# A graph network's second layer: a batch's one-hots times the edge attributes, by one VectorE instruction or by two

## The chip, the cores and the metric

The program runs on 1 core of one Trainium2 chip. Each core has five engines that run side by side and meet through semaphores: TensorE (PE in the profile, its weight loads PEld), VectorE (DVE), ScalarE (ACT), GpSimd (POOL) and SyncE (SP). The metric is the device time of one execution in microseconds; from several runs the median is told.

## The reference, cut to what matters

Two layers of a graph network over 6,250 nodes and 200,000 edges; each layer's result is added to its input and normalised. The change is in the second layer (`_L1_gnn_ref`), whose edges each have 16 scalars, 4 harmonics and a source and a target node:

```python
h = silu(edge_scalars @ Wfc1/4);  w = h @ Wfc2/8          # 192 weights of an edge
e0, e1 = f0[edge_src], f1[edge_src]                       # the source node's features: 64 and 32 x 3
sh0, sh1 = edge_attr_sh[:, :1], edge_attr_sh[:, 1:4]      # the edge's 4 harmonics
mid0 = w0 * e0 * sh0;                mid1 = w3 * (e1 . sh1) / sqrt(3)
mid2 = w1 * e0 * sh1;                mid3 = w2 * e1 * sh0
smean(v) = segment_sum(v, edge_dst) / count               # mean over the edges of a target node
conv = smean(...) @ Wl2_s, Wl2_v;    out = sc + alpha * conv
```

The 200,000 edges are sorted by target, so that a run of edges adds to few neighbouring nodes.

## The kernel before, in words

The first layer takes the span up to about 3164 us; the rest is the second layer, the block that begins with `s_meet` and whose tiles have the prefix `q_`. (Further on stands another form of this layer for edges that are out of order, which these inputs don't enter.)

The edges come in tiles of 128, one edge per partition. Four tiles are a **quad**, two quads a **batch** (`QUAD` 4, `BATCH` 8), and there are 1568 / 8 = 196 batches, four to a round of the loop (`AHEAD` 4, 49 rounds).

The harmonics are not multiplied into the messages. A message is only weights times gathered features (`prod`). The sum over the edges of a target node is a matrix product with a one-hot matrix, and the harmonics sit in that matrix: for each edge, four rows of 32 columns, a row for each harmonic, which hold the harmonic at the edge's target among 32 nodes and zero elsewhere. This is `onehot_sh`, 8 x 4 x 32 = 1024 numbers in each partition for a batch. VectorE makes it in `onehots` (L2937): L2941 compares the numbers 0 to 31 with the edges' targets (`onehot`, 256 numbers), L2946 adds the one-hots of a quad (for the counts), and L2948 multiplies the one-hots, each repeated four times, with the harmonics `a4`, each repeated 32 times.

The engines share the work in this way:
- **TensorE** goes in steps, two to a batch, one for each quad (`step`, L3196). A step sums an earlier quad's messages (`node_sums`: 32 products at L3172 and one at L3175), then makes a quad's edge weights (`edge_weights`, L3159, 8 products); the first step of a batch also makes the next batch's hidden layer (L3149), and in later steps of a round come the products for a finished node tile (L3180 to L3194). The step ends by raising `s_step`. `node_sums` of a batch's first quad is in the second step of the batch that follows, that of its second quad one step later; it waits for the batch's `s_oh`.
- **VectorE** goes through a batch in a written order (`iteration`, L3018). First `scalars` (L2957), a transpose of the edge scalars two batches ahead. Then for each quad: wait for TensorE's step (`stepped`), read two slot numbers into registers (L2973), add a quad's sums to two running slots (`add`, L2980, twice), wait for the quad's gathered rows and multiply them with the weights (`message`, L2965 and L2967, twice each). After both quads, `onehots` for the batch that follows. In a round's second batch come `clear` (L2986) and `normalise` (L3012, L3016), in its fourth `finish` (L2991 to L3008), all for a finished node tile of an earlier round.
- **GpSimd** gathers the source nodes' rows with indirect DMAs, four for each quad (`gather`, L2918), into a ring of eight quads. A gather waits until the ring's place is free (`s_msg`) and for a step that lies three back.
- **SP** loads the scalars (L2845) and the harmonics (L2850) four batches ahead; the second waits until `onehots` has used the place (`s_oh`). In the same queue stand a node tile's load of the base (L2854) and the store of the result (L2858).
- **ScalarE** applies silu, writes the gathers' indices, and copies sums out.

An instruction of VectorE waits only where a `wait_ge` stands ahead of it; between L2948 and what follows it in program order there is none on its result.

Of the kernel before, what the change touches and what calls it, by code (L numbers as in the profile page):

```python
# [8 lines left out]
ALU = mybir.AluOpType  # L9
# [3 lines left out]
P = 128  # L13
# [32 lines left out]
QUAD = 4  # L46
# [541 lines left out]
def gnn_kernel(nc, A, out, scratch):  # L588
# [14 lines left out]
    with outer:  # L603
# [39 lines left out]
        with nc.cleanup_on_exit(), ExitStack() as ctx:  # L643
            sb, ps = sb_in(ctx), ps_in(ctx)

            def sem(n):
                return nc.alloc_semaphore(name=n)
# [328 lines left out]
            with ExitStack() as main:  # L976
# [41 lines left out]
                h = 2.0 ** -0.5  # L1018
# [1739 lines left out]
        with ExitStack() as sems, nc.Block() as block:  # L2758
            with ExitStack() as ctx:
                sb, ps, sem = sb_in(ctx, "q_"), ps_in(ctx, "q_"), sem_in(sems, "q_")  # L2760
                AHEAD, BATCH = 4, 2 * QUAD
# [16 lines left out]
                a4 = sb("a4", [P, AHEAD, 2, QUAD * 4])  # L2778
# [3 lines left out]
                onehot_sh = sb("onehot_sh", [P, AHEAD, BATCH, 4, 32])  # L2782
# [34 lines left out]
                s_index, s_hot, s_hsum, s_oh = sem("index"), sem("hot"), sem("hsum"), sem("oh")  # L2817
# [110 lines left out]
                def _(dve):  # L2928
# [8 lines left out]
                    def onehots(t, h):  # L2937
                        k = t * AHEAD + h
                        dve.sem_inc(s_begun, 1)
                        oh = onehot[:, h, :, :]  # L2940
                        nc.vector.tensor_tensor(oh, numbers.unsqueeze(1).broadcast_to([P, BATCH, 32]),  # L2941
                                                dst_q[:, bass.ds(k * 2, 2), :].rearrange("p j v -> p (j v)").unsqueeze(2).broadcast_to([P, BATCH, 32]),
                                                ALU.is_equal).then_inc(s_hot, 1)
                        dve.wait_ge(s_hot, k + 1)
                        with nc.allow_low_precision("sums of four zeros and ones are exact"):
                            nc.vector.tensor_reduce(hot_sum[:, h, :, :], oh.rearrange("p (g v) m -> p g m v", v=QUAD), AX.X, ALU.add).then_inc(s_hsum, 1)  # L2946
                        dve.wait_ge(s_a4[h], (t + 1) * 16)
                        nc.vector.tensor_tensor(onehot_sh[:, h, :, :, :], oh.unsqueeze(2).broadcast_to([P, BATCH, 4, 32]),  # L2948
                                                a4[:, h, :, :].rearrange("p g (v c) -> p (g v) c", c=4).unsqueeze(3).broadcast_to([P, BATCH, 4, 32]),
                                                ALU.mult).then_inc(s_oh, 1)  # L2950

                    def scalars(t, h):
                        k = t * AHEAD + h
# [64 lines left out]
                    def iteration(t, tile=None, before=None, last=False):  # L3018
                        for h in range(AHEAD):
                            k = t * AHEAD + h  # L3020
                            if not (last and h >= AHEAD - 2):
                                scalars(t + (h + 2) // AHEAD, (h + 2) % AHEAD)
                            for g in range(2):
                                j = k * 2 + g
                                stepped(dve, j)
                                if not isinstance(j, int) or j >= LATE:
                                    add(j - LATE, 1 - g)
                                message(t, h, g)
                            if not (last and h == AHEAD - 1):
                                onehots(t + (h + 1) // AHEAD, (h + 1) % AHEAD)  # L3030
                            if h == 1 and tile is not None:
                                clear(tile)
                            if h == 1 and before is not None:
                                normalise(before)
                            if h == 3 and tile is not None:
                                finish(tile)

                    scalars(0, 0)
                    scalars(0, 1)
                    onehots(0, 0)  # L3040
                    dve.wait_ge(s_w, WEIGHTS)
                    nc.vector.tensor_tensor(wl2[:, :, :], wl2[:, :, :], factor2[:, :].unsqueeze(2).broadcast_to([P, 6, OUT]), ALU.mult).then_inc(s_scaled, 1)
# [332 lines left out]
```

## Time and profile before

| | us |
|---|---|
| median of 3 runs | 5876.28 |
| lowest and highest run | 5861.08, 5876.89 |
| profiled execution: device time | 5866.5 |
| profiled execution: span | 5864.9 |
| granted clock of TensorE, mean share of full speed | 0.793 |

| engine | busy us | share of the span | instructions |
|---|---|---|---|
| PE | 4237.8 | 72% | 32221 |
| PEld | 3196.1 | 54% | 32221 |
| DVE | 4042.5 | 69% | 7610 |
| ACT | 1179.9 | 20% | 3380 |
| POOL | 3186.6 | 54% | 3256 |

Busy time is the time in which an engine executes; waits on semaphores and reads of registers don't count. The chain of waits follows the work that ended last back to what released it, so that a share of it is time which the end depended on. "Issue" in it is time in which the engine waited for nothing that the profile shows; "DVEq" is VectorE's sequencer, which reads registers and waits, while the engine behind it may still be working off earlier instructions. A line number with an L is a line of the kernel.

### The profile page before, as it was taken

To read this page: it belongs to the slowest core of one execution; us is meant where nothing else is said; L and a number is where in the kernel's file an instruction comes from. 1 tells how busy PE (TensorE), PEld (TensorE's weight loads), DVE (VectorE), ACT (ScalarE), POOL (GpSimd) and SP (SyncE) were. 2 spreads that over 40 slices of the span, in tenths; PEclk is the share of its full clock that TensorE was granted. 3 is DMA by queue.
4 is the path that set the end of the run, shared out by engine and by line. 5 is a ranking of instruction groups with operands and counts; after the bars stand their busy time and mean duration, and the time that the engine had idled before them with its cause. 6 is when DMAs were issued, how large, how long until landed. Compare 5 with 4: busy or idle time off the path is not lost. (4 is left out here: it accounts for less than half of the span.)

```text
span 5864.9 us, 110231 instructions
## 1 busy us (share of the span) xinstructions
PE 4237.8 (72%) x32221; PEld 3196.1 (54%) x32221; DVE 4042.5 (69%) x7610; ACT 1179.9 (20%) x3380; POOL 3186.6 (54%) x3256
## 2 busy tenths in 40 slices
PE   4777777677777777769997667676666666766766
PEld 3555555555555555569996444444444444444444
DVE  8988888888888886558874555555555555555554
ACT  1332222232323232310003011111111111111111
POOL 0566666666666666640004655555555555555553
PEclk7787877787777777779998877777787777777777
DMA  5333333334333334359973222222222222222221
GB/s 157 92 101 100 101 100 100 100 100 101 99 101 100 99 98 104 93 168 303 303 242 90 59 59 56 59 58 57 56 57 56 57 57 59 58 58 57 59 57 41
DMA packets 585264, 567.67 MB, mean 97 GB/s; under 512 B 180293, under 2 KB 473638, under 8 KB 584854
## 3 DMA queue, kind: packets, MB, share of 16 engines
q0 software_dynamic: 150528, 258.71, 16.3%
q1 hardware_dynamic: 401238, 230.91, 16.0%
q10 hardware_dynamic: 33408, 76.99, 4.1%
q8 instruction: 40, 0.66, 0.1%
q14 instruction: 50, 0.41, 0.0%
HBM read 407.78 MB, written 158.52 MB: 97 GB/s over the span
## 5 line engine op out<-in xcount | busy, mean ns | idle before, releaser
L2918 POOL DMA_INDIRECT q_fg<-f,q_index x1568 | 1543.3, 984 | 1115.9 <-issue 469.0
L1062 POOL DMA_INDIRECT messages<-stage,place x1568 | 1575.9, 1005 | 863.7 <-issue 454.9
L1362 PE MATMUL ps_m<-by_attr,turned 128*128 128x160 f32 x6272 | 1164.0, 339 | 270.2 <-issue 264.2
L1362 PEld LDWEIGHTS ps_m<-by_attr,turned 128*128 128x128 f32 x6272 | 1053.3, 216 | 414.1 <-issue 401.9
L3172 PE MATMUL q_ps_m<-q_prod,q_onehot_sh 128*32 128x160 f32 x12544 | 807.9, 367 | 415.7 <-DVE q_sums L2980 207.5
L2980 DVE SCALAR_TENSOR_TENSOR q_sums<-q_ps_m,split_q,q_sums 128x161 f32 x784 | 301.9, 385 | 1104.2 <-issue 955.1
L3159 PE MATMUL q_ps_w<-q_wfc,q_hidden 64*128 64x192 f32 x3136 | 630.1, 432 | 305.7 <-issue 284.0
L3172 PEld LDWEIGHTS q_ps_m<-q_prod,q_onehot_sh 128*32 128x32 f32 x12544 | 476.7, 131 | 663.2 <-issue 373.0
L1149 DVE STREAM_TRANSPOSE turned<-masked 128x2048 f32<-128x2048 f32 x196 | 453.0, 2311 | 311.7 <-remote 224.2
L3159 PEld LDWEIGHTS q_ps_w<-q_wfc,q_hidden 64*128 64x128 f32 x3136 | 390.7, 236 | 463.2 <-issue 424.2
L1330 PE MATMUL ps_y<-w_xy,xt 32*128 32x256 f32 (+3 forms) x1176 | 438.0, 629 | 212.6 <-ACT xz L1247 139.5
L1155 DVE STREAM_TRANSPOSE by_attr<-by_node 128x2048 f32<-128x2048 f32 (+1 forms) x294 | 548.0, 1916 | 14.2 <-issue 12.0
L1142 DVE SCALAR_TENSOR_TENSOR masked<-rel_t,quarter,nat 128x512 f32<-128x512 f32 (+1 forms) x784 | 536.8, 747 | 20.3 <-issue 16.1
L1276 ACT COPY stage<-ps_m 128x320 f32<-128x320 f32 x784 | 314.8, 440 | 964.6 <-remote 562.5
L1934 PE MATMUL ps_g<-rows_in,local 128*128 128x161 f32 x3328 | 458.2, 300 | 22.1 <-DVE local L1890 22.1
L1934 PEld LDWEIGHTS ps_g<-rows_in,local 128*128 128x128 f32 x3328 | 458.0, 190 | 22.8 <-DVE local L1890 22.8
L1250 ACT ACTIVATE by_node<-ps_y 128x256 f32<-128x256 f32 (+1 forms) x980 | 376.9, 497 | 432.3 <-remote 183.0
L2967 DVE TENSOR_TENSOR q_prod<-q_ps_w,q_fg 128x384 f32<-128x384 f32 x784 | 396.8, 548 | 0.0
L1330 PEld LDWEIGHTS ps_y<-w_xy,xt 32*128 32x128 f32 (+1 forms) x1176 | 145.3, 214 | 432.2 <-issue 267.7
L3065 ACT ACTIVATE q_hidden<-q_ps_u 128x256 f32<-128x256 f32 x392 | 129.0, 381 | 997.0 <-PE q_ps_u L3149 564.7
L2965 DVE TENSOR_TENSOR q_prod<-q_ps_w,q_fg 128x256 f32<-128x256 f32 x784 | 292.1, 414 | 4.2 <-PE q_ps_u L3149 4.2
L1890 DVE TENSOR_TENSOR local<-iota,rows_in 128x512 f32<-128x512 f32 x416 | 284.9, 685 | 13.5 <-issue 7.6
(263 smaller groups left out, 3887.8 us busy)
## 6 DMA issues: line engine op xcount, KB each, us to landing
nat<-in_edge_attr SPq DMA_DIRECT2D x392, 256.0 KB
rows_in<-messages ACTq DMA_DIRECT2D x208, 324.0 KB, 3.5
rows_in<-messages SPq DMA_DIRECT2D x208, 324.0 KB, 3.4
messages<-stage,place POOLq DMA_INDIRECT x1568
q_fg<-f,q_index POOLq DMA_INDIRECT x1568
q_a<-in_edge_attr SPq DMA_DIRECT2D x196, 64.0 KB
messages<-zeros SPq DMA_DIRECT2D x25, 324.0 KB, 3.1
xw<-in_x SPq DMA_DIRECT2D x98, 80.0 KB
```

What stands on the lines that cost most here:

```text
L1062: nc.gpsimd.indirect_dma_start(out=msgs, out_offset=bass.IndirectOffsetOnAxis(ap=place[:, r, k:k + 1], axis=0), in_=stage[:, r, k, :], in_ ...
L1142: last = nc.vector.scalar_tensor_tensor(masked[:, part * MASK_TILES * 4:(part + 1) * MASK_TILES * 4, :], at.unsqueeze(2).broadcast_to([P, ...
L1149: nc.vector.transpose(turned[:, r, half, :], masked[:, :, :].rearrange("p t w -> p (t w)")).then_inc(s_turn, 1)
L1155: nc.vector.transpose(by_attr[:, r, :, c, :].rearrange("p k c h -> p c k h"), by_node[:, r, c, :]).then_inc(s_attr, 1)
L1250: nc.scalar.activation(by_node[:, r, c, b], bank[:, at:at + size].rearrange("p (b c) -> p c b", b=8), ACT.Copy, scale=factor).then_inc(s_e ...
L1330: return nc.tensor.matmul(bank[:, at:at + cols.stop - cols.start], source[rows, :], weights[rows, cols], start=True, stop=True, tile_posit ...
L1362: last = nc.tensor.matmul(ps_m[g % BANKS][:, k % 2 * D0:k % 2 * D0 + D0], turned[:, r, half, k * P:(k + 1) * P], by_attr[:, r, k, :, half] ...
L1934: last = nc.tensor.matmul(ps_g[u % BANKSZ][:, 0:W1_], local[:, u % RINGZ, j, :], rows_in[:, u % RINGZ, j, 0:W1_], start=(j == 0), stop=(j ...
L2918: nc.gpsimd.indirect_dma_start(out=fg[:, i, place_of(v), :], out_offset=None, in_=f_tab, in_offset=bass.IndirectOffsetOnAxis(ap=index[:, i ...
L2967: last = nc.vector.tensor_tensor(prod[:, h % 2, at, part, NS:D0].rearrange("p v (i u) -> p v i u", u=NV), w[:, :, c:c + NV].unsqueeze(2).b ...
L3159: last = nc.tensor.matmul(ps_w[:, g, half, b, 0:192], hidden[rows, par, 2 * g + b, :], wfc2[rows, :], start=True, stop=True, tile_position ...
L3172: nc.tensor.matmul(ps_m[strip, g, 0:D0], oh_sh[:, strip], prod[:, h % 2, g * QUAD + place_of(v), 1 if c < 3 else 0, :], start=(v == 0), st ...
```

## The change

L2948 multiplied the whole batch at once. It becomes a loop over the two quads: each instruction takes four of the eight tiles, 4 x 4 x 32 = 512 numbers per partition. The operands and what is computed are the same. The semaphore `s_oh` is raised by the second of the two.

```diff
                         dve.wait_ge(s_a4[h], (t + 1) * 16)
-                        nc.vector.tensor_tensor(onehot_sh[:, h, :, :, :], oh.unsqueeze(2).broadcast_to([P, BATCH, 4, 32]),
-                                                a4[:, h, :, :].rearrange("p g (v c) -> p (g v) c", c=4).unsqueeze(3).broadcast_to([P, BATCH, 4, 32]),
-                                                ALU.mult).then_inc(s_oh, 1)
+                        attr = a4[:, h, :, :].rearrange("p g (v c) -> p (g v) c", c=4)
+                        for g in range(BATCH // QUAD):
+                            at = slice(g * QUAD, (g + 1) * QUAD)
+                            last = nc.vector.tensor_tensor(onehot_sh[:, h, at, :, :], oh[:, at, :].unsqueeze(2).broadcast_to([P, QUAD, 4, 32]),
+                                                           attr[:, at, :].unsqueeze(3).broadcast_to([P, QUAD, 4, 32]), ALU.mult)
+                        last.then_inc(s_oh, 1)
```

## Rows read from the trace of the kernel before

**Rows 1.** Busy us of each engine (instructions) in the second layer's stretch.
```profile
core 0: us, PE busy (x) PEld busy (x) DVE busy (x) ACT busy (x) POOL busy (x), PEclk, DMA share, GB/s
3164.00:5865.00 2701.00, 1835.66 (x18816) 1291.90 (x18816) 1503.90 (x3632) 384.00 (x1021) 1543.32 (x1568) 0.76 0.24 57
```
**Rows 2.** Waits of VectorE, 3164 to 5865: us in total, times, longest.
```profile
DVE q_sums L2980 <- issue: 955.1, 425, 9.2
...
DVE q_prod L2965 <- PE q_ps_u L3149: 4.2, 1, 4.2
```
**Rows 3.** Chain of waits: by line from 3300 to 5700; the page's, by engine.
```profile
by line: issue 25.5%; PE q_ps_w L3159 12.9%; DVEq L2973 10.5%; PE q_ps_m L3172 9.8%; DVE q_prod L2967 5.5%; another core or an unknown queue 5.2%; DVE q_sums L2980 5.1%; DVE q_prod L2965 4.4%; PE q_ps_u L3149 3.3%; DVE q_onehot_sh L2948 3.2
...
PE 16%; issue 11%; DVE 10%; DVEq 6%; another core or an unknown queue 2%; ACT 0%; ACTq 0%
```
**Rows 4.** VectorE's instruction groups, 3164 to 5865: busy us, mean ns, idle before.
```profile
L2967 DVE TENSOR_TENSOR q_prod<-q_ps_w,q_fg 128x384 f32<-128x384 f32 x784 | 396.8, 548 | 0.0
...
L2965 DVE TENSOR_TENSOR q_prod<-q_ps_w,q_fg 128x256 f32<-128x256 f32 x784 | 292.1, 414 | 4.2 <-PE q_ps_u L3149 4.2
L2948 DVE TENSOR_TENSOR q_onehot_sh<-q_onehot,q_a 128x1024 f32<-128x1024 bf16 x196 | 238.1, 1215 | 0.0
...
L2941 DVE TENSOR_TENSOR q_onehot<-iota,dst_q 128x256 bf16<-128x256 f32 x196 | 81.8, 417 | 0.0
```
**Rows 5.** Chain in order of time: first and last of 88 pieces naming L2948.
```profile
3227.02 0.06 DVE q_onehot_sh L2948
...
3227.11 0.30 DVEq L2973
...
5785.48 1.21 DVE q_onehot_sh L2948
5786.69 0.07 DVE q_gate L2991
```
**Rows 6.** Line 1890, first layer: ns of one, least/median/most.
```profile
L1890 DVE TENSOR_TENSOR local<-iota,rows_in x416: 683/685/694, 2585.5 to 3040.5; 128x512 f32<-128x512 f32 x139
```
**Rows 7.** VectorE in order of time: start us, us for all of the entry.
```profile
4220.50 1.01 DVE L2967 TENSOR_TENSOR q_prod<-q_ps_w,q_fg 128x384 f32<-128x384 f32 x2
4221.43 0.47 DVE L2941 TENSOR_TENSOR q_onehot<-iota,dst_q 128x256 bf16<-128x256 f32 x1
...
4222.43 1.22 DVE L2948 TENSOR_TENSOR q_onehot_sh<-q_onehot,q_a 128x1024 f32<-128x1024 bf16 x1
4223.56 0.30 DVE L2957 STREAM_TRANSPOSE q_scal_t<-q_a 128x128 f32<-128x128 f32 x1
...
4236.91 1.21 DVE L2948 TENSOR_TENSOR q_onehot_sh<-q_onehot,q_a 128x1024 f32<-128x1024 bf16 x1
...
5480.88 1.22 DVE L2948 TENSOR_TENSOR q_onehot_sh<-q_onehot,q_a 128x1024 f32<-128x1024 bf16 x1
```
**Rows 8.** GpSimd in order of time; ahead of it, its group from 3164 to 5865.
```profile
L2918 POOL DMA_INDIRECT q_fg<-f,q_index x1568 | 1543.3, 984 | 1115.9 <-issue 469.0 <-remote 241.6 <-PE q_ps_u L3149 170.4
...
3208.69 1.82 POOL L2918 DMA_INDIRECT q_fg<-f,q_index  x1 [0.30 <-issue]
...
4221.44 0.95 POOL L2918 DMA_INDIRECT q_fg<-f,q_index  x1 [0.30 <-issue]
...
4237.50 1.44 POOL L2918 DMA_INDIRECT q_fg<-f,q_index  x1 [0.30 <-issue]
4239.24 0.94 POOL L2918 DMA_INDIRECT q_fg<-f,q_index  x1 [0.30 <-issue]
...
5481.05 1.86 POOL L2918 DMA_INDIRECT q_fg<-f,q_index  x1 [0.30 <-issue]
...
5697.59 1.81 POOL L2918 DMA_INDIRECT q_fg<-f,q_index  x1 [0.30 <-issue]
```
**Rows 9.** Who waits for L2948: engines' waits, and SP's queue.
```profile
  PE q_ps_w L3159: 7.9, 8
...
SPq L2850 <- DVE q_onehot_sh L2948: 1089.8, 94, 14.9
```

## The prediction

> **What bounds the kernel now.** I read the busy times of the second layer's stretch first. From 3164 to 5865 us, 2701 us in all, the matrix engine (PE) is busy 1836, GpSimd (POOL) 1543 and VectorE (DVE) 1504 [rows 1]. No engine is full, so the stretch is set by a hand-over between engines. The waits of VectorE, second, say which one: nearly all of its idle time, 955 us in 425 waits, stands ahead of the running sums of L2980, with the label "issue" [rows 2]. That is the place where VectorE waits for TensorE's step and reads two slot numbers into registers. Ahead of L2965, where it waits for the gathered rows, it idled once, for 4.2 us: the gathers are in time. The chain of waits, third, taken from 3300 to 5700 us, confirms this: TensorE's two products have 12.9% and 9.8%, VectorE's own instructions some 4 to 5% each, and the instruction that is changed, L2948, has 3.2%; in the page's chain by engine, over the whole span, GpSimd has no share at all [rows 3].
>
> That last share is the base of the sum. 3.2% of 2400 us is 76.8 us; over the whole 2701 us it makes 86.4 us, and by 1.215 us for one instruction [rows 4] this is 71 of the 196. So VectorE's work at this place is on the path in 71 batches. In the other 125 it ends before the step that VectorE waits for next. Both kinds are seen in the pieces of the chain: in the first of 88 pieces that name L2948 it holds the path for 0.06 us and the register reads of the next sum carry it on, in the last it holds the path for its whole 1.21 us [rows 5].
>
> **The change part by part.** Removed: per batch one multiplication over 1024 elements per partition, 1215 ns [rows 4]. Added: two over 512. No 512-element form of it stands in this stretch. The nearest row is the same operation, a tensor by tensor with both inputs in SBUF, over 512 elements in the first layer: 683 to 694, median 685 ns [rows 6]. A line through L2965 and L2967 (256 elements at 414 ns, 384 at 548) [rows 4] gives 548 + 128 x 1.047 = 682 ns. I take 685.
>
> Two instructions in a row overlap at their ends: a pair of L2967 takes 1.01 us where twice 548 would be 1.096, and L2957 begins 1.13 us after a L2948 of 1.22 [rows 7]. That is 0.085 us each time. The pair therefore takes 2 x 685 - 85 = 1285 ns in place of 1215, or 70 ns more per batch.
>
> Bounds of the 70 ns: a price under zero is excluded, because the time per element rises as these instructions get shorter (1.19 ns at 1024, 1.34 at 512, 1.43 at 384 in L2967, 1.62 at 256). Zero is the lower end. The upper end has no overlap, 2 x 685 - 1215 = 155 ns, and a second half that meets a gather: a L2941 that ran together with a gather's start took 0.47 us against 0.42 [rows 4, 7, 8], which adds some 50 ns, 205 in all. I take 70, from the row of a pair.
>
> Where it falls: 71 batches x 70 ns = 5.0 us on the path. In the other 125 it lies in VectorE's wait ahead of L2980 and costs nothing; if that cover were gone, all 196 would pay, 13.7 us. At the upper price these are 14.6 and 40.2 us.
>
> What else hangs on the instruction: the semaphore of the products (s_oh) comes 70 ns later, since only the second half raises it. TensorE first uses a batch's products in the second step of the batch that follows it, over a batch after they are made, and in the whole stretch it was named as waiting for L2948 for 7.9 us in 8 cases [rows 9]. SP's loads of the four edge attributes wait for the same count, 94 times and 1090 us in all [rows 9], but what they load is for four batches on, and behind them in SP's queue stand loads of the same distance and the node tile's store and load. A batch lasts 2701 / 196 = 13.8 us, so 70 ns reach nobody there. No wait is added. Nothing is moved past a queue.
>
> **GpSimd and the SBUF port.** A gather that GpSimd starts while L2948 runs is held. One that began 0.59 us after a L2948 took 1.44 us, one at 0.17 us took 1.86, where others take 0.94 [rows 8]: both ended 2.03 us after L2948 began, some 0.81 after it ended. A gather therefore asks for something at about 0.13 us of its time that L2948 has until its end. Between two halves it may come free. In the changed kernel a gather that starts at 0.59 asks at 0.72, inside the second half (0.60 to 1.285), and should take 1.51 us; one that starts at 0.17 asks at 0.30 and should be let go at the first half's end. There are 13 of the second kind, from 3208 to 5697 us (first and last in [rows 8]). Gains here are worth nothing as long as VectorE does not wait for the rows.
> The Trainium skill, "SBUF — State Buffer", section "Who interferes with whom", explains the hold: a VectorE instruction with two SBUF inputs and a GpSimd instruction that reads SBUF share a port pair, whichever starts first has it for its whole length, and the other fully blocks. By that rule a gather that got in between the halves would hold the second half to its own end; this is the second rival below. The L2941 that lost only 0.05 us to a gather beside it speaks against so long a hold.
>
> **The sum.** The profiled execution took 5866.5 us (5864.9 of span and 1.6 around it); 5866.5 + 5.0 = 5871.5. The median of the runs is 5876.3, 9.8 above that execution, so for a median I forecast 5876.3 + 5.0 = 5881 us. What this measurement can tell from no change is about 0.3%, 17.6 us; the runs of one and the same kernel lie 15.8 us apart.
>
> **Rivals.**
> Hidden: the lateness is taken up by TensorE's own stalls ("issue" gaps are a quarter of the chain [rows 3]), and the time stays 5876. For it: the path changes hands between engines several times in a batch. Against it: in the last piece of [rows 5] and those like it VectorE runs straight on into the next sum, with nothing to absorb 70 ns.
> The port goes to GpSimd between the halves (slower): the waiting gather takes it at the end of the first half, and the second half waits for the gather's remaining 0.81 us. If this happened in all 71 batches on the path it would be 71 x 0.81 = 57.5 us, 5881 + 57 = 5938; it decides the sign from (17.6 - 5.0) / 0.81 = 16 such batches on. For it: GpSimd starts a gather during or shortly ahead of nearly every L2948, as in the rows shown. Against it: only 13 gathers ask before 0.60, which is 10.5 us if every one of them counted, and the L2941 with 0.47.
> Gathers come sooner (faster): held gathers cost GpSimd 1543.3 - 1568 x 0.945 = 62 us [rows 8]; if the rows were what the steps wait for and half of the holding went, 31 us would be saved, 5876 + 5 - 31 = 5850. Against it: VectorE's single wait of 4.2 us for them [rows 2].
> The full price (205 ns in all 196 batches, 40 us) would need both bounds at once; it is in the range's upper part only.
>
> **How the numbers follow.** My forecast, +5 us: 0.58, with a range of its own from 5868 to 5892 (zero to 13.7 us, and the scatter of a median). Hidden: 0.16. The port taken: 0.12. Gathers sooner: 0.08. A shift of the hand-over that none of these describes: 0.06, of it 0.04 slower and 0.02 faster. Faster by over 0.3%: 0.08 + 0.02 = 0.10. Slower: 0.12 + 0.04 = 0.16. Within: 0.58 + 0.16 = 0.74. The range for 8 in 10 runs from 5860, under which only the gathers' case lies (the lowest run of the unchanged kernel was 5861), to 5900, which holds the on-path sum at the upper price, 5876 + 14.6, and some scatter.
>
> **What the changed profile would show.** L2948 with 392 instructions of 512 elements at 680 to 690 ns; the second begun 0.60 us after the first, the next instruction 1.20 us after the first; a share of the chain near 3.2% x 1285 / 1215 = 3.4%; the wait ahead of L2980 down by up to 125 x 0.07 = 9 us; no wait of note ahead of L2965; gathers of 1.86 us gone, those of 1.44 now about 1.5. The forecast is wrong if the second half begins later than 0.7 us after the first in many batches (the port), if the 512-element form takes over 750 ns, or if the waits ahead of L2980 shrink by tens of microseconds.

## The result and the profile after

The changed kernel takes 5916.7 us (median of 10 runs, 5908.5 to 5930.5) against 5875.3 for the kernel before (10 runs, 5859.4 to 5876.9). The ratio is 1.0079, with a 95% interval from 1.0068 to 1.0090: 0.8% slower, some 41 to 46 us. The forecast was 5881 with a range up to 5900, "within 0.3%". It missed.

The instruction groups of the second layer after the change, in the form of [rows 4] and of the first line of [rows 8] (busy us, mean ns | idle before it):

```profile
L2918 POOL DMA_INDIRECT q_fg<-f,q_index x1568 | 1505.0, 960 | 1190.8 <-issue 487.1 <-remote 230.7 <-PE q_ps_u L3152 179.5
L2951 DVE TENSOR_TENSOR q_onehot_sh<-q_onehot,q_a 128x512 f32<-128x512 bf16 x392 | 253.3, 687 | 0.0
L2968 DVE TENSOR_TENSOR q_prod<-q_ps_w,q_fg 128x256 f32<-128x256 f32 x784 | 292.0, 414 | 4.8 <-PE q_ps_u L3152 4.2 <-issue 0.5
L3162 PE MATMUL q_ps_w<-q_wfc,q_hidden 64*128 64x192 f32 x3136 | 627.6, 436 | 359.3 <-issue 345.8 <-DVE q_prod L2970 9.4 <-ACT q_hidden L3068 2.1
```

The line of TensorE's edge weights in the kernel before, which the prediction did not read (L3159, now L3162), from the same view:

```profile
L3159 PE MATMUL q_ps_w<-q_wfc,q_hidden 64*128 64x192 f32 x3136 | 630.1, 432 | 305.7 <-issue 284.0 <-DVE q_prod L2967 9.3 <-DVE q_onehot_sh L2948 7.9
```

Three things are to be seen. The pair of halves costs VectorE what was forecast, 687 ns each. VectorE still does not wait for the rows (4.8 us against 4.2). But the gathers have got shorter, 960 ns in the mean against 984 in [rows 8], and TensorE stands idle ahead of its edge-weight products for 54 us more, all of it "issue": time in which no semaphore of another engine holds it. Taken over all of TensorE's lines in this layer, "issue" goes from 597 to 670 us. What is added are long gaps: 465 of over 0.7 us, 510 us in all, where the kernel before has 344 with 369 us. The waits of VectorE, in the view of [rows 2], show the same time from the other side; it stands where it stood, ahead of the running sums, which wait for TensorE's step:

```profile
DVE q_sums L2983 <- issue: 998.2, 440, 12.3
```

How the gathers got shorter shows in two places of the changed kernel in order of time, first VectorE (an entry of two is the pair), then GpSimd:

```profile
4283.01 1.29 DVE L2951 TENSOR_TENSOR q_onehot_sh<-q_onehot,q_a 128x512 f32<-128x512 bf16 x2
4284.21 0.31 DVE L2960 STREAM_TRANSPOSE q_scal_t<-q_a 128x128 f32<-128x128 f32 x1
...
4323.15 1.31 DVE L2951 TENSOR_TENSOR q_onehot_sh<-q_onehot,q_a 128x512 f32<-128x512 bf16 x2
4324.39 0.62 DVE L2989 COPY q_sums<-q_zero 128x644 f32 x1
```
```profile
4283.67 1.44 POOL L2918 DMA_INDIRECT q_fg<-f,q_index  x1 [0.30 <-issue]
...
4323.74 0.95 POOL L2918 DMA_INDIRECT q_fg<-f,q_index  x1 [0.30 <-issue]
```

The gather that begins 0.66 us after the pair is held as in [rows 8]: it ends 2.10 us after the pair's start. The one that begins at 0.59 us falls into the seam between the halves and takes 0.95 us, as if nothing ran beside it. The second half pays little for that: the next instruction begins 1.24 us after the pair's start and not 1.20, 0.04 us. In the kernel before 106 gathers begin under L2948, 62 of them at 0.58 to 0.60 us, so the seam at 0.60 us lies just where they come.

### The profile page after: what moved, and what is told of

It reads as the page before. It is cut to its first block and busy times, and to the rows that moved or that the text cites. A ratio compares the mean times of both kernels' runs of the same rounds, so it can differ in the third digit from the quotient of the medians.

```text
span 5909.9 us, 110427 instructions
## 1 busy us (share of the span) xinstructions
PE 4252.0 (72%) x32221; PEld 3210.3 (54%) x32221; DVE 4062.1 (69%) x7806; ACT 1178.5 (20%) x3380; POOL 3146.5 (53%) x3256
## 5 line engine op out<-in xcount | busy, mean ns | idle before, releaser
L2918 POOL DMA_INDIRECT q_fg<-f,q_index x1568 | 1505.0, 960 | 1190.8 <-issue 487.1
L3162 PE MATMUL q_ps_w<-q_wfc,q_hidden 64*128 64x192 f32 x3136 | 627.6, 436 | 359.3 <-issue 345.8
L3162 PEld LDWEIGHTS q_ps_w<-q_wfc,q_hidden 64*128 64x128 f32 x3136 | 396.7, 239 | 524.5 <-issue 489.1
```

The source lines that it names most:

```text
L2918: nc.gpsimd.indirect_dma_start(out=fg[:, i, place_of(v), :], out_offset=None, in_=f_tab, in_offset=bass.IndirectOffsetOnAxis(ap=index[:, i ...
L3162: last = nc.tensor.matmul(ps_w[:, g, half, b, 0:192], hidden[rows, par, 2 * g + b, :], wfc2[rows, :], start=True, stop=True, tile_position ...
```

## The experiments

Theory G: the seam lets gathers go sooner, and TensorE loses time beside gathers that lie differently. Its rivals: theory L, VectorE's lateness of 70 to 105 ns costs more than the trace's chain says, and theory S, any split in two of like size costs this, by its second instruction. Each group was timed beside the kernel before on its own chip; the first group's level is some 100 us lower than that of the others, so only ratios are compared between groups. Of each edit the main lines are shown; what else it leaves out or moves stands in its expectation.

**Lateness without a seam (e1_filler).**
```diff
                                                 ALU.mult).then_inc(s_oh, 1)
+                        nc.vector.memset(pad[:, 0:72], 0.0)
```


> One multiplication over the whole batch, as in the kernel before, followed by a memset of 72 columns of an unused tile, which makes VectorE late by about 70 ns per batch and touches neither the gathers' port nor the number of multiplications. Theory G (the gathers, no longer held for the whole of the multiplication, start sooner and TensorE stalls more beside them): within 10 us of the kernel before, gathers at a mean of 984 ns. Theory L (VectorE's lateness of 70 to 105 ns per batch is what costs 46 us, through a chain that is longer than the one in the trace): 30 to 60 us slower than before.

Measured: 5776.4 us against 5775.7, ratio 1.0006 (0.9993 to 1.0018).

```profile
L2919 POOL DMA_INDIRECT q_fg<-f,q_index x1562 | 1540.8, 986 | 1049.0 <-issue 484.7 <-remote 202.0 <-PE q_ps_u L3151 168.6
```

The added memset takes 118 ns, some of it under the end of the instruction ahead, in every batch: what follows begins 1.22 us after the multiplication's start, and not 1.13 as in [rows 7]. The gathers are held as before (986 ns) and the time stays. Theory L falls. The lateness alone costs 3.5 us by the ratio, at most 10: the size that the prediction gave it.

**A seam ahead of the gathers (e2_uneven).**
```diff
-                        for g in range(BATCH // QUAD):
+                        for lo, hi in ((0, 1), (1, BATCH)):
```


> Two multiplications, of 1 and of 7 tiles of the eight. Same number of instructions and the same lateness as in the changed kernel, but the seam between them lies some 0.2 us after the first one's start, ahead of the place (about 0.59 us) where most gathers begin, so that these stay held to nearly the end. Theory G: within 15 us of the kernel before, gathers at a mean of 975 to 990 ns. Theory L: 30 to 60 us slower, as the changed kernel.

Measured: 5768.7 us, ratio 0.9985 (0.9972 to 0.9998); gathers at 986 ns, TensorE's "issue" over all its lines 555 us, where e1_filler, beside it, has 567. Two instructions with the same lateness, and no loss. This speaks for G and against L.

**No gathers, with one and with two multiplications (e3_nogather_one, e4_nogather_two).**
```diff
                     for i in range(RING):
                         gather(0, i)
-                    with pool.Fori(1, ROUNDS) as t:
-                        for i in range(RING):
-                            gather(t, i)
```


> The kernel before without its gathers after the first round: the messages reuse the first eight quads' rows (the result is another), everything else stays. If TensorE's stalls of about 0.7 us come with the gathers, they go, and the time falls by several hundred us (TensorE's gaps within its runs of products add up to some 850 us in the trace of before). If they have another source, the time falls by under 100 us.

> The changed kernel, two multiplications of four tiles each, without its gathers after the first round (the result is another). Against the same with one multiplication: theory G: 0 to 14 us slower, the plain price of 70 ns in up to 196 batches. Theory L: 30 to 60 us slower, as with the gathers.

Measured: 5097.1 and 5098.4 us, ratios 0.8828 (0.8809 to 0.8847) and 0.8827 (0.8809 to 0.8845). Without gathers the split costs nothing that can be told. And without gathers the time falls by 679 us. The line is of the kernel with one multiplication; with two the products take 429.1 us, 400 ns each, and no "issue" is named ahead of them:

```profile
L3156 PE MATMUL q_ps_w<-q_wfc,q_hidden 64*128 64x192 f32 x3136 | 431.3, 400 | 40.5 <-DVE q_prod L2964 34.7 <-issue 3.4 <-ACT q_hidden L3062 2.1
```

"Issue" ahead of the edge weights was 284 us and is 3.4; over all of TensorE's lines it was 597 and is 9. TensorE's idle time with no owner belongs to the gathers.

**The changed kernel again, with two other seams (e5_changed_again, e6_three_five, e7_five_three).** The edits differ from that of e2_uneven in the seam only: `((0, 3), (3, BATCH))` and `((0, 5), (5, BATCH))`.

> The changed kernel itself, timed beside the experiments of this group, as their measure: 1.006 to 1.010 of the kernel before, whatever the level of both.

> Two multiplications, of 3 and of 5 tiles. The seam lies some 0.47 us after the first one's start (384 elements), ahead of the 0.59 us at which most gathers begin. Theory G (a seam at or behind a gather's start lets it go sooner, and TensorE stalls more beside it): within 15 us of the kernel before, gathers at a mean of 975 to 990 ns. Theory S (any split into halves of like size costs 46 us, by the second instruction's start or the lateness): 30 to 60 us slower than before, as the split of 4 and 4.

> Two multiplications, of 5 and of 3 tiles. The seam lies at about 0.73 us, behind the start of most of the held gathers, which should be let go there, 0.35 us sooner than in the kernel before. Theory G: 15 to 50 us slower than before, gathers at a mean of 960 to 975 ns. Theory S: 30 to 60 us slower. A time within 10 us of before speaks against theory G.

Measured, against 5873.9: 4 and 4, 5911.7, ratio 1.0076 (1.0060 to 1.0092); 3 and 5, 5880.0, 1.0014 (1.0003 to 1.0024); 5 and 3, 5904.3, 1.0053 (1.0040 to 1.0066). The gathers of 4 and 4 take 961 ns in the mean. The gathers and TensorE's node sums of 3 and 5, then those of 5 and 3:

```profile
L2918 POOL DMA_INDIRECT q_fg<-f,q_index x1568 | 1541.1, 983 | 1129.3 <-issue 466.8 <-remote 239.4 <-PE q_ps_u L3151 183.3
L3174 PE MATMUL q_ps_m<-q_prod,q_onehot_sh 128*32 128x160 f32 x12544 | 804.3, 371 | 407.0 <-DVE q_sums L2982 219.7 <-issue 183.8
```
```profile
L2918 POOL DMA_INDIRECT q_fg<-f,q_index x1568 | 1504.7, 960 | 1184.7 <-issue 486.3 <-remote 256.9 <-PE q_ps_u L3151 168.2
L3174 PE MATMUL q_ps_m<-q_prod,q_onehot_sh 128*32 128x160 f32 x12544 | 810.7, 371 | 433.5 <-issue 232.6 <-DVE q_sums L2982 198.3
```

This is the sharpest pair. The kernels of 3 and 5 and of 4 and 4 do the same work with the same number of instructions; the seam is one tile earlier, at some 0.47 us, ahead of the gathers at 0.59. The gathers stay held (983 ns) and the loss shrinks from 0.76% to 0.14%, about the plain price. With the seam behind them (5 and 3) they are let go at the seam, and most of the loss is back. Theory S falls. TensorE's "issue" goes along when all its lines are taken together: 670, 582 and 645 us for 4 and 4, 3 and 5, 5 and 3, against 597 in the kernel before; 510, 375 and 489 us of it lie in gaps of over 0.7 us, against 369. The edge weights alone (328, 300 and 309 us, against 284) do not tell the three apart.

The chain of waits of e5_changed_again, from 3300 to 5700 us, stands for that of the changed kernel, whose own chain the trace follows back for only a part of the span:

```profile
by line: issue 26.7%; PE q_ps_w L3162 13.1%; PE q_ps_m L3175 10.1%; DVEq L2976 10.0%; another core or an unknown queue 5.6%; DVE q_prod L2970 5.2%; DVE q_sums L2983 5.1%; DVE q_prod L2968 4.1%; PE q_ps_u L3152 3.4%; DVE q_onehot_sh L2951 3.
```

Against [rows 3] "issue" rose from 25.5 to 26.7%, the two products of TensorE by 0.2 and 0.3 points, and those of VectorE's lines that are shown in full did not rise. What such a stall looks like, in the same kernel: TensorE's edge weights of a step, then GpSimd at that time.

```profile
4656.65 0.41 PE L3162 MATMUL q_ps_w<-q_wfc,q_hidden 64*128 64x192 f32 x1 [0.26 <-issue]
4658.10 0.48 PE L3162 MATMUL q_ps_w<-q_wfc,q_hidden 64*128 64x192 f32 x1 [1.04 <-issue]
...
4662.40 0.48 PE L3162 MATMUL q_ps_w<-q_wfc,q_hidden 64*128 64x192 f32 x1 [0.96 <-issue]
4663.83 0.79 PE L3162 MATMUL q_ps_w<-q_wfc,q_hidden 64*128 64x192 f32 x2 [0.95 <-issue]
```
```profile
4657.38 0.94 POOL L2918 DMA_INDIRECT q_fg<-f,q_index  x1 [0.30 <-issue]
...
4661.13 0.95 POOL L2918 DMA_INDIRECT q_fg<-f,q_index  x1 [0.30 <-issue]
```

One product every 1.4 us. They wait for nobody that the profile names. Four of the five gaps of about a microsecond lie beside gathers; the last, ahead of 4663.83, opens 0.8 us after the last gather here has ended.

**Later gathers in the changed kernel (e8_late_gathers).**
```diff
                         pool.sem_inc(s_begun, 1)
+                        if i % 2 == 1:
+                            nc.gpsimd.memset(pad[:, :], 0.0).then_inc(s_pad, 1)
+                            pool.wait_ge(s_pad, t * AHEAD + i // 2 + 1)
+                            pool.sem_inc(s_begun, 1)
```


> The changed kernel (4 and 4), in which GpSimd sets 384 columns of an unused tile to zero, some 0.4 us, and waits for it ahead of every odd quad's four gathers, so that these begin later again. Theory G, in its simple form (sooner gathers cost, later ones give it back): 20 us or more faster than the changed kernel, towards the kernel before. Theory S: no change against the changed kernel, or slower by GpSimd's added work.

Measured: 5846.5 us, ratio 0.9953 of the kernel before (0.9939 to 0.9967), 65 us faster than the changed kernel beside it.

```profile
L2920 POOL MEMSET q_pad<- 128x384 f32 x196 | 83.5, 426 | 264.7 <-PE q_ps_u L3158 159.3 <-issue 63.8 <-remote 41.6
L3168 PE MATMUL q_ps_w<-q_wfc,q_hidden 64*128 64x192 f32 x3136 | 573.1, 425 | 228.6 <-issue 209.1 <-DVE q_prod L2976 15.1 <-ACT q_hidden L3074 2.1
```

GpSimd does 83.5 us of useless work, and the kernel becomes faster than either: TensorE's "issue" at the edge weights falls to 209 us, over all its lines to 589. The start of the gathers has the lever, in both directions.

**Later gathers in the kernel before (e9_one_late, e10_one_later, e11_step_later).** The same edit on the kernel before, with 384 columns and with 1024; and, in the third, a wait for a later step:
```diff
-                            stepped(pool, n - 3)
+                            stepped(pool, n - 2)
```


> The kernel before (one multiplication) with GpSimd's 384 columns of zeros ahead of every odd quad's gathers, some 0.43 us, as in e8_late_gathers. Theory G (when a gather begins decides how much TensorE and the hand-over lose): the gathers are later than in the kernel before, 10 to 45 us faster than before. If the late gathers only made up for the lost hold in e8, and later than before is no better: within 10 us of before, or slower.

> The same with 1024 columns, about 1.1 us. Theory G in its simple form (the later the better, while VectorE does not wait for the rows): faster than e9_one_late by 10 us or more. If there is a best place, or what counts is which piece of TensorE's work the gathers meet: not faster than e9_one_late, perhaps slower than before.

> The kernel before, in which a quad's gathers wait for the step that lies two back and not three: later by half a batch, 6.9 us, so that they meet the other step's work. If only the side of the batch counts (which of TensorE's two steps the gathers stand beside): a shift of either sign of up to 60 us, with VectorE's waits ahead of L2965 still under 20 us. If later is better without limit: faster than e10_one_later.

Measured, against 5880.8: 5859.4 us, ratio 0.9965 (0.9953 to 0.9977); 5987.8, 1.0187 (1.0173 to 1.0201); 5879.6, 1.0001 (0.9992 to 1.0009). 0.43 us later gains in this kernel too. 0.96 us later loses 1.9%, though VectorE waits for the rows no more than before (4.2 us). Half a batch later changes nothing. So "sooner costs, later gains" is no rule. That it counts which piece of TensorE's work the gathers meet would fit, but no run here shows it. The loss of e10_one_later is also of another kind: TensorE's "issue" over all its lines is 560 us and not 597, but its busy time is 1907 us where the kernel before has 1834, and one edge-weight product takes 450 ns where it took 432. The chain has gone over to TensorE:

```profile
by line: issue 24.8%; PE q_ps_m L3178 17.6%; PE q_ps_w L3165 16.6%; PE q_ps_u L3155 8.4%; DVEq L2979 6.1%; another core or an unknown queue 4.9%; DVE q_prod L2973 3.3%; PE q_ps_u L3187 2.9%; DVE q_sums L2986 2.8%; DVE q_prod L2971 2.6%; DVE
```

and from 3180 to 5700 us the granted clock, a mean over TensorE's two levels of 1.2 and 2.4 GHz, was 0.72 of full speed, where the kernel before has 0.77, e5_changed_again 0.74 and e8_late_gathers 0.78: the slower the kernel, the lower the clock in these four. It does not hold for all, as e9_one_late is faster than the kernel before at 0.76. Whether the clock is a cause or follows the gaps is not told apart here.

**The rows without GpSimd (e12_plain_loads).**
```diff
+                            sp.dma_start(fg[:, i, place_of(v), :], f_tab[v * P:v * P + P, :]).then_inc(s_fg[i], 16)
```
(in SP's loop, eight for each batch, after `stepped(sp, n - 3)`; GpSimd's loop is gone)

> The kernel before, in which the rows come by plain loads of the same size from SP, always the same 512 rows (the result is another), and GpSimd does nothing in the second layer. If the stalls of TensorE belong to GpSimd's making of descriptors: they go, as without any gathers (second layer under 2100 us, total 600 us or more under before). If they belong to the transfers themselves (82 KB each into SBUF): TensorE's gaps stay, less than 200 us gained. SP's own issue time, 8 times some 0.4 us in a batch of 13.8, should not bound it.

Measured: 5105.0 us, ratio 0.8682 (0.8669 to 0.8696); without any gathers it was 0.8828, on the other chip. As many rows are loaded, though always the same 512, and none of the gain is lost. The first fence is a stretch of time (busy us of each engine with instructions, granted clock, DMA share, GB/s), the second TensorE in order of time:

```profile
3200.00:5000.00 1800.00, 1276.35 (x17912) 1010.10 (x17911) 1422.76 (x3433) 361.20 (x966) 0.00 (x0) 0.82 0.34 81
```
```profile
4203.21 0.92 PE L3171 MATMUL q_ps_w<-q_wfc,q_hidden 64*128 64x192 f32 x8 [0.29 <-DVE q_prod L2979]
```

81 GB/s flow, where the changed kernel moves 57, and eight edge-weight products take 0.92 us. So transfers into SBUF at this rate do not stop TensorE here; its stalls come with GpSimd's indirect DMAs. What of them does it (GpSimd's own work, the indirect addressing, the scattered rows) this pair does not tell apart.

## Why the prediction was wrong

- **The price of the pair: right.** 687 ns against 685, the next instruction 1.20 us after the first start where no gather comes between. The 5 us on the path are in keeping with e1_filler (3.5 us), e3 against e4 (1.3) and the seam of 3 and 5 (0.14%, 8 us).
- **The gathers at the seam: wrong.** The prediction let a gather ask for the port at 0.13 us of its time and so put the gathers of 0.59 us inside the second half, 1.51 us long. They took 0.95. The row that it had used was right (a held gather ends 2.03 us after L2948 began), its reading was not: it took the hold to last until the instruction's end and put the difference into the gather. The gathers let through at 0.59 ask at once; by 2.03 less 0.95, the hold of the whole multiplication ends some 0.13 us before its recorded end. The same comes out where a first part is held: under 687 ns a gather begun at some 0.17 us took 1.33, under the 815 ns of five tiles one begun at 0.59 took 1.04.
- **"Gains here are worth nothing as long as VectorE does not wait for the rows": the step that failed.** It is true that VectorE does not wait, before and after. But the gathers have a second way to the end, TensorE, and the sum had no term for it. What the runs showed in its place, as TensorE's "issue" over all its lines in this layer: 597 us before; 9 without gathers; 670 (4 and 4) and 645 (5 and 3) where the seam lets the gathers go sooner, and 582 (3 and 5) where it does not. VectorE's wait ahead of L2980, forecast to fall by up to 9 us, rose by 43. The prediction saw that "issue" gaps are a quarter of the chain and used them, in the rival "hidden", as a cushion that takes up lateness. It never asked what they were made of. They were the largest single item of the path, so their cause had to be named before anything beside them was called free.
- **The rival of the taken port** had the sign and the place right, and the wrong way. Its price, the second half held for 0.81 us, did not come: the trace has 0.04 us where a gather slips in. The rule of the Trainium skill on which it leaned ("SBUF — State Buffer", section "SBUF: two separate sides": whichever starts first has the pair for its whole length) agrees with the held gathers, but for the last 0.13 us, and not with this 0.04 us; here the measurement decides.
- **The bounds** reached to 5900 because the upper price was taken only from VectorE's rows. The chance of slower, 0.16, was too low: the change moves the gathers in time, and [rows 8] said so. What came belongs to its last case, a shift of the hand-over that no rival describes, with 0.04 for slower. None of its three signs of being wrong came either, as all three look at VectorE: the second half begins at 0.60 us, takes 687 ns, and the waits ahead of L2980 grew.

What stays open: by which path GpSimd's indirect DMAs stop TensorE, and why these shifts of the gathers have the sign that they have. The gaps move between the steps of a round; no run here follows one gather to one gap. Two readings narrow it. The loading of program code does not show as the cause: from 3400 to 5780 us the queues of kind "instruction" moved nothing in the kernel before and in the changed one, and 305 and 407 of the long gaps lie there. And a long gap often opens as a gather ends: 235 of the 465 begin 0.8 to 1.2 us after a gather's start, where 23% of the time lies. So it may be what follows a gather, and not the gather itself, that TensorE meets; this is not shown.

## What to carry to other kernels

Name the cause of "issue" time on the busiest engine before you call anything beside it hidden: here it was a third engine's indirect DMAs, which no wait in the profile names. An instruction that holds a shared port also sets when another engine starts; cutting it in two moves that start, and the place of the seam against the other engine's rhythm decides more (0.14% or 0.76%) than the added instruction. Where gathers are in time, try to shift their start by some tenths of a microsecond on the chip: the changed kernel with such a shift took 5846.5 us and the kernel before with it 0.9965 of its time, both faster than either kernel here, and a shift over twice as long lost 1.9%.

## What the runs showed of the hardware

TensorE loses time in this kernel to GpSimd's indirect DMAs: without them, or with as many rows by plain loads at a higher rate of transfer (81 GB/s for 57), the kernel is 11.7 and 13.2% faster.

L2948, a VectorE multiplication with both inputs in SBUF, holds a gather that starts under it, to some 0.13 us before its recorded end. Under L2965 and L2967, which read PSUM beside SBUF, 386 gathers began in the kernel before and none took over 0.97 us. Between the two halves the hold leaves a gap of less than 0.1 us: gathers begun up to 0.62 us after the first half's start go through whole (0.95 us), those from 0.63 us on are held. The 59 that went through cost the instruction behind the pair 0.04 us each.
